# Order of the last two groups' weights in two expert stages

## The diff under test

Both in the list of loads and in TensorE's program the last two groups are interleaved: first layer of group 6 (in order of use), first layer of group 7, second layer of group 6, second layer of group 7. Which semaphore value frees a slot is looked up by the turn. The routing of the last group is spread ahead of its hidden layer; the products with the other groups and six warm-up transposes stand behind the outputs of the last group but one; the warm-ups of 10, 20 and 6 go.

```diff
--- before.py
+++ after.py
@@ -101,9 +101,14 @@
         in_slot = [None] * (KEPT + EXTRA)
         self.loads, self.where, self.spare = [[] for _ in range(LAYERS)], {}, []
         last = [(order[-1], 1, EG // UE - 1) for order in self.order]
+        used = {}
         for layer, order in enumerate(self.order):
-            units = [(n, which, half) for n in order for which in (0, 1) for half in range(EG // UE)]
-            steps = {u: 2 * (layer * GROUPS + order.index(u[0])) + u[1] for u in units}
+            turns = [(n, which) for n in order for which in (0, 1)]
+            turns[-3], turns[-2] = turns[-2], turns[-3]
+            units = [(n, which, half) for n, which in turns for half in range(EG // UE)]
+            steps = {u: 2 * layer * GROUPS + turns.index(u[:2]) for u in units}
+            used.update({steps[u]: (self.o_done if u[1] else self.h_done, layer * GROUPS + order.index(u[0]) + 1)
+                         for u in units})
             if layer:
                 for slot in range(KEPT - LENT):
                     free_after[slot] = steps[in_slot[slot]]
@@ -118,7 +123,7 @@
                 if unit not in held:
                     slot = min(range(KEPT + EXTRA), key=lambda i: free_after[i])
                     after = free_after[slot]
-                    freed = (self.o_done if after % 2 else self.h_done, after // 2 + 1) if after >= 0 else None
+                    freed = used[after] if after >= 0 else None
                     if unit == last[layer]:
                         arrives[slot] = [(sem, 16 * (layer + 1)) for sem in self.part_loaded]
                         self.loads[layer].append([(unit, slot, freed, loaded, part, PARTS)
@@ -914,7 +919,7 @@
                     nc.tensor.matmul(bank[st][:, 0:D], route[:, st * P:(st + 1) * P], o_all, start=False, stop=False,
                                      skip_group_check=True)
 
-                for i, n in enumerate(order):
+                def hidden(i, n):
                     h_banks = [bank[2 * (i % 2) + c] for c in range(2)]
                     if i == 0:
                         pe.wait_ge(S["merged_ready"], 1)
@@ -932,20 +937,8 @@
                                 ins.then_inc(weights.h_done, 1)
                             elif i == 0:
                                 ins.then_inc(weights.quarter_done, 1)
-                    if i == 0:
-                        pe.wait_ge(S["b1_loaded"], 32)
-                        biases(0)
-
-                        pe.wait_ge(S["b2_loaded"], 16)
-                        nc.tensor.matmul(bank[7][0:E, 0:D], ident[B_ROW:B_ROW + E, B_ROW:B_ROW + E], b2, start=True, stop=False,
-                                         skip_group_check=True).then_inc(S["b2_placed"], 1)
-                        pe.wait_ge(S["sel"], 1 + EG)
-                        pe.wait_ge(S["b2_placed"], 1)
-                        warm_up(nc, bank[5], ident, 5)
-                    elif i < LAST:
-                        place(i - 1)
-                    else:
-                        warm_up(nc, bank[5], ident, 6)
+
+                def turn_hidden(i):
                     pe.wait_ge(S["gelu"], i + 1)
                     if i:
                         pe.wait_ge(S["ht_ready"], i)
@@ -955,58 +948,74 @@
                         ins = nc.tensor.transpose(bank[4 + k // (MH // 2)][:, k % (MH // 2) * P:(k % (MH // 2) + 1) * P],
                                                   hid[:, k:HID:MH], ident[:, :])
                     ins.then_inc(S["ht_psum"], 1)
-                    if 0 < i < LAST:
-                        biases(i + 1)
-                    if i == LAST:
-                        for st in range(2, ST):
-                            nc.tensor.matmul(bank[st][:, 0:D], ident[:, :], x[:, st, :], start=True, stop=False,
-                                             skip_group_check=True)
+
+                def outputs(n, ks, js):
+                    for k in ks:
+                        for j in js:
+                            ins = nc.tensor.matmul(bank[6][j * EQ:j * EQ + 1, 0:D], hid_t[:, k, j:j + 1],
+                                                   weights.expert(layer, n, 1, j)[:, k, :], start=(k == 0),
+                                                   stop=(k == MH - 1), skip_group_check=True)
+                    return ins
+
+                def group_outputs(i, n):
                     pe.wait_ge(S["ht_ready"], i + 1)
                     if i:
                         pe.wait_ge(S["o_ready"], i)
                     else:
                         pe.wait_ge(S["o_zero"], 1)
-
-                    def outputs(ks, js):
-                        for k in ks:
-                            for j in js:
-                                ins = nc.tensor.matmul(bank[6][j * EQ:j * EQ + 1, 0:D], hid_t[:, k, j:j + 1],
-                                                       weights.expert(layer, n, 1, j)[:, k, :], start=(k == 0),
-                                                       stop=(k == MH - 1), skip_group_check=True)
-                        return ins
-
-                    if i < LAST:
-                        for half in range(EG // UE):
-                            weights.wait(pe, layer, n, 1, half)
-                        outputs(range(MH), range(EG)).then_inc(weights.o_done, 1)
-                        if i == 0:
-                            biases(1)
-                        if i == LAST - 1:
-
-                            pe.wait_ge(S["pick_last"], 1)
-                            nc.tensor.matmul(bank[4][:, :], pick_last.rearrange("e j q -> e (j q)"), route, start=True,
-                                             stop=True).then_inc(S["route_last_psum"], 1)
-                            place(i)
-
-                            for st in range(2):
-                                nc.tensor.matmul(bank[st][:, 0:D], ident[:, :], x[:, st, :], start=True, stop=False,
-                                                 skip_group_check=True)
-                            warm_up(nc, bank[5], ident, 10)
-                            pe.wait_ge(S["o_all_ready"], 1)
-                            for st in range(2):
-                                other_groups(st)
-                            warm_up(nc, bank[5], ident, 20)
+                    for half in range(EG // UE):
+                        weights.wait(pe, layer, n, 1, half)
+                    outputs(n, range(MH), range(EG)).then_inc(weights.o_done, 1)
+
+                for i, n in enumerate(order[:LAST]):
+                    hidden(i, n)
+                    if i == 0:
+                        pe.wait_ge(S["b1_loaded"], 32)
+                        biases(0)
+
+                        pe.wait_ge(S["b2_loaded"], 16)
+                        nc.tensor.matmul(bank[7][0:E, 0:D], ident[B_ROW:B_ROW + E, B_ROW:B_ROW + E], b2, start=True, stop=False,
+                                         skip_group_check=True).then_inc(S["b2_placed"], 1)
+                        pe.wait_ge(S["sel"], 1 + EG)
+                        pe.wait_ge(S["b2_placed"], 1)
+                        warm_up(nc, bank[5], ident, 5)
                     else:
-
-                        weights.wait(pe, layer, n, 1, 0)
-                        outputs(range(MH), range(UE))
-                        for st in range(2, ST):
-                            other_groups(st)
-                        for part in range(PARTS):
-                            weights.wait(pe, layer, n, 1, 1, (part,))
-                            ks = range(part * MH // PARTS, (part + 1) * MH // PARTS)
-                            ins = outputs(ks, range(UE, EG))
-                        ins.then_inc(weights.o_done, 1)
+                        place(i - 1)
+                    turn_hidden(i)
+                    if i:
+                        biases(i + 1)
+                    if i < LAST - 1:
+                        group_outputs(i, n)
+                    if i == 0:
+                        biases(1)
+
+                pe.wait_ge(S["ht_ready"], LAST)
+                pe.wait_ge(S["pick_last"], 1)
+                nc.tensor.matmul(bank[4][:, :], pick_last.rearrange("e j q -> e (j q)"), route, start=True,
+                                 stop=True).then_inc(S["route_last_psum"], 1)
+                hidden(LAST, order[LAST])
+                for st in range(2):
+                    nc.tensor.matmul(bank[st][:, 0:D], ident[:, :], x[:, st, :], start=True, stop=False,
+                                     skip_group_check=True)
+                turn_hidden(LAST)
+                for st in range(2, ST):
+                    nc.tensor.matmul(bank[st][:, 0:D], ident[:, :], x[:, st, :], start=True, stop=False,
+                                     skip_group_check=True)
+                group_outputs(LAST - 1, order[LAST - 1])
+                place(LAST - 1)
+                pe.wait_ge(S["o_all_ready"], 1)
+                for st in range(ST):
+                    other_groups(st)
+                warm_up(nc, bank[7], ident, 6)
+
```

(42 more changed lines are left out.)

## The program it belongs to

```python
def _L0_ffn_ref(x, gate_w, gate_b, w1, w2):       # b=8, s=512, d=256, E=32 experts, H=1024, K=8
    logits = jnp.einsum('bsd,ed->bse', x, gate_w) + gate_b
    probs = jax.nn.softmax(logits, axis=-2)        # over the tokens
    vals_t, idx_t = jax.lax.top_k(probs.transpose(0, 2, 1), K)
    ...
    merged = jnp.einsum('bked,bke->bed', tok, vals)    # one vector of 256 per expert
    h = jnp.einsum('bei,eih->beh', jnp.concatenate([merged, ones], -1), w1)
    h = jax.nn.gelu(h, approximate=False)
    o = jnp.einsum('bej,ejo->beo', jnp.concatenate([h, ones], -1), w2)
    out_tok = jnp.einsum('beo,bke->bkeo', o, vals).reshape(b, K * E, d)
    out = jnp.zeros_like(x).at[jnp.arange(b)[:, None], flat_idx].add(out_tok)
    return out
x = x + _L0_ffn_ref(_layernorm(x, axis=-1), L0_ffn_gate_w, L0_ffn_gate_b, L0_ffn_w1, L0_ffn_w2)
```

## Where the time went without the edit

| | |
|---|---|
| time, median of 3 | 609.53 us (608.48 to 610.31) |
| profiled execution, span of its slowest core | 608.6 us (cores 599.7 to 608.6) |
| PE busy | 448.5 us (74%) |
| DVE, ACT, POOL busy | 224.3, 146.2, 131.2 us |
| HBM read | 141.90 MB |
| weights: expert_slot and moe_expert_slot <- in_w | 54 DMAs of 2048 KB, 28 of 512 KB |

### Profiler output for the unedited kernel

How to read it: one execution, slowest core, us unless ns; L and a number is a source line. 1 busy time by engine, 2 the same in 40 slices (tenths; PEclk the granted TensorE clock), 3 DMA queues, 4 the chain that set the end, 5 groups by cost and what they waited for, 6 DMA issues and landing times. The chain is left out here.

```text
span 608.6 us, 10190 instructions; the slowest of 8 cores (599.7 to 608.6 us)
## 1 busy us (share of the span) xinstructions
PE 448.5 (74%) x4443; PEld 220.0 (36%) x4443; DVE 224.3 (37%) x332; ACT 146.2 (24%) x253; POOL 131.2 (22%) x147
## 2 busy tenths in 40 slices
PE   5991365645999995475798995875989998553797
PEld 5430000000475331121355474674666332211253
DVE  2537999999941000000004839521243000000000
ACT  1655544443221010000012657110022101000010
POOL 0007566767310000000004714910001000000000
PEclk8885556556789999777799998797599999777799
DMA  5977898424459999999972030089907999999992
GB/s 136 305 149 195 296 316 264 139 76 166 153 212 332 323 348 342 339 337 340 343 260 55 18 72 2 1 289 320 363 3 281 289 364 339 348 335 327 352 345 107
DMA packets 42460, 145.77 MB, mean 240 GB/s; under 512 B 12560, under 2 KB 15184, under 8 KB 28592
## 3 DMA queue, kind: packets, MB, share of 16 engines
q1 hardware_dynamic: 42416, 145.12, 73.1%
HBM read 141.90 MB, written 3.21 MB: 238 GB/s over the span
## 5 line engine op out<-in xcount | busy, mean ns | idle before, releaser
L634 PE MATMUL psum<-ring,sel 128*32 128x512 f32 x128 | 53.3, 926 | 55.2 <-DVE ring L563 55.2
L381 POOL TENSOR_TENSOR ring<-expert_slot 128x1024 f32<-128x1024 f32 x32 | 75.6, 2367 | 82.6 <-DMA expert_slot<-bc_scratch 45.5
L928 PE MATMUL psum<-expert_slot,moe_merged 128*1 128x512 f32 x512 | 66.1, 662 | 31.8 <-DMA expert_slot<-in_w 31.8
L178 PE MATMUL psum<-ident 128*128 128x128 f32 x459 | 72.8, 310 | 8.7 <-PEq L67 3.6
L551 DVE TENSOR_TENSOR_SCAN psum<-psum,ring 128x1024 f32<-128x1024 f32 x32 | 73.1, 2284 | 5.2 <-POOL ring L381 5.2
L973 PE MATMUL psum<-expert_slot,moe_hidden_t 128*1 128x256 f32 x768 | 59.7, 434 | 17.4 <-DMA expert_slot<-in_w 16.8
L797 ACT ACTIVATE moe_xln_then_hidden<-psum 128x1024 f32<-128x1024 f32 x16 | 16.4, 1025 | 213.1 <-PE psum L928 197.5
L178 PEld LDWEIGHTS psum<-ident 128*128 128x128 f32 x459 | 58.6, 159 | 16.7 <-issue 11.5
L847 DVE COPY moe_hidden_t<-psum 128x32 f32<-128x32 f32 x16 | 3.1, 192 | 142.2 <-PE psum L955 142.2
L852 DVE COPY moe_route_t_then_o<-psum 128x256 f32<-128x256 f32 x16 | 6.8, 425 | 115.4 <-PE psum L973 115.4
L973 PEld LDWEIGHTS psum<-expert_slot,moe_hidden_t 128*1 128x1 f32 x768 | 22.8, 93 | 55.2 <-issue 33.3
(11 more groups left out here) (239 smaller groups left out, 517.5 us busy)
## 6 DMA issues: line engine op xcount, KB each, us to landing
expert_slot<-in_w SPq DMA_DIRECT2D x46, 2048.0 KB, 28.1
moe_expert_slot<-in_w SPq DMA_DIRECT2D x8, 2048.0 KB, 25.6
expert_slot<-in_w SPq DMA_DIRECT2D x28, 512.0 KB, 13.1
expert_slot<-dx_scratch SPq DMA_DIRECT2D x28, 128.0 KB, 3.7
expert_slot<-delta_scratch SPq DMA_DIRECT2D x28, 128.0 KB, 4.0
ring<-in_W_inT SPq DMA_DIRECT2D x2, 512.0 KB, 8.2
expert_slot<-bc_scratch SPq DMA_DIRECT2D x4, 256.0 KB, 9.0
c_rep<-bc_scratch SPq DMA_DIRECT2D x4, 256.0 KB, 9.8
```

What stands on the lines that cost most here:

```text
L178: nc.tensor.transpose(bank[:, 0:P], ident[:, :], ident[:, :])
L381: nc.gpsimd.tensor_tensor(ring[k % RING][:, :, :], dx_rep[u % 2][:, :, :], free_bcast(b_rep[:, g, :], 1, 2), ALU.mult).then_inc(S["bx_read ...
L634: ins = nc.tensor.matmul(YB[t % 2][rows, :], sel[:, :], ring[k % RING][:, i, :], start=False, stop=(k % NG == NG - 1), skip_group_check=True)
L928: ins = nc.tensor.matmul(h_banks[c][j * EQ:j * EQ + 1, :], merged[:, t, e:e + 1], weights.expert(layer, n, 0, j)[:, t, c * BANK:(c + 1) * ...
```

## Measured

New time over old: 1.0071, so slower.

The kernel after takes 614.47 us in the median (610.43 to 625.86) beside 610.05 us before on the same chips: ratio 1.0071, 95% interval [1.0055, 1.0088], so 4.3 us slower, give or take one. In some executions, whatever the kernel, the cores of one die or both are granted a lower clock and the time is some per cent longer (625.86 us, with four cores at about 0.76, is one), and the ratios leave these out. The profiled execution has a span of 612.2 us on its slowest core, core 1.

The account below looks back on a forecast made before the run. TensorE's serial chain was taken to bound each stage end: 12.2 + 6.2 + 4.4 + 7.2 = 30.0 us against 28.2, 3.6 us more in both stages, cut to 2.5. Forecast 612.0 us, range 608.8 to 614.2.

Parts of the forecast that it names:

- the change moves no transfer: Both expert stages: weights arrive without a pause, in the same order of slots and bytes; only TensorE's work moves among landings.
- TensorE's serial chain sets the end: Stage ends before: TensorE's work stands end to end for 28.4 and 28.0 us, and sets each end, not the last landing.
- the chain starts one landing later, 12.2 us: Each stage end: the chain waits for the next landing, two units of 2.10 MB at 343 GB/s, 12.2 us later.
- about 9 us: Each stage end: the last group's hidden layer, Gelu and transposes, about 9 us, leave the end chain.
- the 64 outputs behind the wait run at a clock granted by half: Last group but one: 64 output matmuls take 6.0 to 6.35 us, clock granted by half after waiting; 6.2 in the sum.
- The sum of 1.8 us per stage, 3.6 in both: Each stage's end chain: 12.2 + 6.2 + 4.4 + 7.2 = 30.0 us against 28.2, so 1.8 us more, 3.6 in both.
- the last outputs: End of each stage's chain: the last group's outputs, counted as twice 3.6 us, 7.2 in the sum.
- The cut from 3.6 to 2.5 us: Both stages: 2.5 us taken, as clock loss both times is less certain and a landing can come half a microsecond sooner.
- The strongest way to the other side: Clock full over the wait: 64 outputs take 3.6 us, each stage ends 0.8 us sooner, 607.9 us; no chance of its own.
- each stage costs by itself: Both expert stages: each end chain was counted separately, at 1.8 us more per stage.

## Looking back

### Why the kernel got slower, and by more than predicted

The main cause is the clock that TensorE loses at the end of each expert stage, because a wait for weights has come where warm-up transposes were. The kernel after took 1.0071 of the time before; with 24 warm-up transposes put into that wait, and nothing else changed, it took 1.0012 [0.9994, 1.0030]. So about 3.6 of the 4.3 us hang on the clock over that wait. The other way round, the old order with only its 36 warm-ups per stage removed took 1.0102 [1.0058, 1.0145]; its stage ends grew by 2.7 us in sum on the mean core.

One thing speaks against a clean account: the kernel with the wait filled was first run on another chip, and its four executions there took 613.7 to 623.8 us, beside 610.7 before. Its stage ends were short there too (56.4 us in sum, 56.7 before, 59.7 after the change). The surplus lay between the stages, 152 us instead of 145 on two cores, which were granted a clock of 0.81 where TensorE was over 96% busy and another core had 1.00. Why they were is not known.

- **That the change moves no transfer, and that TensorE's serial chain sets the end: right.** 141.90 MB are read in both kernels, and the last landings are over before the last 64 outputs have finished in the slowest core (6 GB/s from 598 to 602 us, outputs until 606).
- **That the chain starts one landing later, 12.2 us: right.** It was 12.5 us on the mean core (12.57 in stage one, 12.50 in stage two). The forecast's "about 9 us" for the hidden layer, Gelu and transposes that leave the chain was too much, 6.7 us in the trace before, but no sum used it.
- **That the 64 outputs behind the wait run at a clock granted by half: right, at a smaller price.** They took 5.1 to 6.4 us on 15 of 16 stage ends after a wait of 2.7 to 5.1 us, and 3.6 us on 15 of 16 once the wait was filled. The mean was 5.6 us, where the forecast had 6.2. Before, such outputs were slow as well (4.9 to 6.4 us), behind their own wait; from there on the clock was 1.00 to the end of the chain, with 36 transposes in it at a price of about 4 us per stage. The change saved 30 of these per stage, 3.5 us, and took the hidden layer out of the chain, and had to pay 12.5 us of landing for it. The Trainium skill, page "TensorE: Matmul & The Clock Gate", section "HAM oscillation — how this bites in real kernels", describes matmul bursts that start at half clock because the wait for the next transfer idled TensorE; this trace agrees, with 3.8 us of nothing and then a granted clock of 0.68.
- **The sum of 1.8 us per stage, 3.6 in both: near, but by luck.** The end chains grew by 1.26 and 1.80 us on the mean core, 3.1 in sum. Two terms were sized too large: the outputs behind the wait (5.6 us instead of 6.2) and the last outputs (6.2 instead of 7.2 where the clock holds). One was put at nothing without a reason, a second fall of the clock. The 13 stage ends without it grew by only 0.8 us each, from 28.3 to 29.1; the 3 with it, of 33.0 us in the mean, make the rest.
- **The cut from 3.6 to 2.5 us, with all that stands behind those 64 outputs counted at full clock: this is the step that failed.** The cut was made because TensorE might keep the clock over the wait on some stage ends, and because the landing might come sooner. The clock stayed full on 1 of 16, and the landing came no sooner. The chance that was left out lay on the other side: the clock fell once more ahead of and in the last outputs. On 3 of 16 stage ends these took 7.9 to 8.1 us instead of 6.2, with slower products and transposes ahead of them, and the chain was 32.1 to 33.9 us long instead of 29.1. The slowest core of the profiled execution had such a fall, and so had the slowest with the change in the second stage alone. It does not decide the time by itself: in both executions another core fell as well and ended 3.8 and 11.1 us before the slowest. The phase between the stages was put at nothing as well and grew by 0.7 us, in one execution of each kernel.
- **The size of the miss.** The forecast of 612.0 us, with a top of 614.2, started from 609.5 us, and the kernel before took 610.05 us beside the kernel after. Of the 2.5 us between 612.0 and the measured 614.5, 1.8 us are the larger change (4.3 us instead of 2.5) and most of the rest is that start: 4.3 us on top of 609.5 would have stayed below 614.2.
- **The strongest way to the other side, the clock full over the wait and each stage 0.8 us sooner: it came on 1 of 16 stage ends.** That one was 27.0 us long. With the wait filled by transposes the outputs did take 3.6 us, and on the 9 of 16 stage ends where the clock then held to the end the chain was 27.3 us in the mean, 1.0 less than before, so the forecast's 0.8 was near. On the other 7 the clock fell in the last outputs, the chain took 29.7 us, and the kernel was no faster than before (1.0012 [0.9994, 1.0030]).
- **That each stage costs by itself: right.** With the change in the second stage alone the ratio was 1.0036 [1.0015, 1.0056], half.

What stays open is why the clock falls a second time. The warm-ups taken out are not shown to be the reason: in the old order without them it fell in none of the 16 last outputs, and with the wait filled in the new order in 7 of 16. No run put work into the two short waits for VectorE's copies ahead of the last outputs, or split these in two as before. Open too is the phase between the stages, whose instructions are the same: it took 145.7 us on the mean core against 145.0, and 147.8 in the old order without warm-ups. The weights that stay in the slots are other ones in the new order, but not in that run, so they don't explain it; that the end of the stage before acts on the clock of this phase is only argued. A difference between chips is a rival: the three runs made on one chip took 146.2, 146.9 and 147.8 us, the two on another 144.7 and 145.8. It is one profiled execution each.

### What to carry to other kernels

Where a chain of small matmuls ends a stage, count a wait for a transfer at its length plus what the next burst loses at half clock, here 1.5 to 2.8 us for 64 outputs of 3.6 us. Before taking warm-ups off the critical path, look at which idle stretch takes their place; here transposes put into that stretch won back about 3.6 of 4.3 us. Then read the granted clock to the very end of the chain, on every core: filling one wait held the clock for the burst behind it, and not for the last one on 7 of 16 stage ends.

### What was not expected of the hardware

The clock fell while TensorE was busy. From 594 to 598 us in the slowest core of the kernel after, PE was busy 4.00 of 4.00 us at a granted clock of 0.63, and from 598 to 602 busy 4.00 of 4.00 at 0.52. Ahead of it lay 1.8 us with 0.75 us busy, at a clock of 1.00, while VectorE copied twice. The work in it was 32-row products, transposes, and matmuls with one stationary column each. The same two short waits and the same work stand in the 13 stage ends where it did not fall, so they are not shown to be the reason. In the kernel before, with transposes throughout that part, no last outputs fell, 16 of 16, and none did in the old order without these transposes.

Plain 128 x 128 transposes held the clock: with 24 of them in the wait, the 64 matmuls behind it took 3.63 us at a granted clock of 1.00 on 15 of 16 stage ends, instead of 5.1 to 6.4 us. The Trainium skill, page "TensorE: Matmul & The Clock Gate", part 4, "PE-mode transpose", says that matmuls in transpose mode do not count as activity in the way other matmuls do and that the full clock does not engage for them. The float32 transposes of this kernel, which the profile lists as matmuls, measured otherwise, and for them the measurement decides; whether the mode was on in them no run here shows.
